# Two layers of attention with an int8 product and routing: int8 products behind the second weighted sum, logits ahead of the context, slots cleared in portions

**Trace summary.** The page is one execution under the profiler, slowest core; times in us unless marked ns, Lnnn a source line. Parts: engine busy times, 40 slices in busy tenths (PEclk is TensorE's granted clock), DMA queues, the critical chain, the costliest instruction groups (busy, mean ns, idle before and its releaser), DMA issues.

```text
span 1323.5 us, 21134 instructions
## 1 busy us (share of the span) xinstructions
PE 1174.9 (89%) x7688; PEld 854.1 (65%) x7704; DVE 905.9 (68%) x1548; ACT 693.2 (52%) x1053; POOL 310.0 (23%) x330
## 2 busy tenths in 40 slices
PE   6887999969999999799899999755499999999996
PEld 4553656536565566466566666344499999999995
DVE  6457887767777877868788877475466666665662
ACT  3443466554655756655645554522354655566461
POOL 6221141414421211412222222132201201110110
PEclk9999899989999999999999999877699999999999
DMA  8113134171330541332342332264657458547710
GB/s 277 61 35 102 28 111 123 61 233 60 102 105 33 153 113 33 105 89 90 88 140 83 90 101 73 50 202 164 210 175 250 158 211 309 192 156 270 275 55 17
DMA packets 84852, 171.49 MB, mean 130 GB/s; under 512 B 9219, under 2 KB 9859, under 8 KB 82720
## 3 DMA queue, kind: packets, MB, share of 16 engines
q1 hardware_dynamic: 80928, 162.20, 38.4%
q0 software_dynamic: 3840, 8.18, 1.7%
HBM read 140.64 MB, written 34.18 MB: 132 GB/s over the span
## 4 chain that ended last, share of the span: by engine, by line
PE 57%; DVE 24%; issue 7%; ACT 4%; DMA 3%; POOL 2%; SPq 1%; DVEq 0%; ACTq 0%; POOLq 0%
PE bank L296 14%; PE bank L298 14%; PE bank L297 14%; DVE negm L1112 7%; PE bank L1646 3%; DVE inv L1168 2%; PE bank L1674 2%; PE bank L1678 2%; DVE c_full L1176 2%; DVE xs L1197 2%; PE bank L1721 2%; SPq L324 1%; PE bank L1603 1%; DMA c_full<-inv_scratch 1%; DVE amax L1217 1%
## 5 line engine op out<-in xcount | busy, mean ns | idle before, releaser
L703 ACT ACTIVATE probs<-bank 128x512 f32<-128x512 f32 x256 | 131.9, 602 | 92.2 <-PE bank L1653 92.1
L1112 DVE TENSOR_REDUCE negm<-bank 128x4 f32<-128x512 f32 x256 | 158.4, 682 | 0.4 <-PE bank L1609 0.4
L296 PE MATMUL bank<-tT_hi,w_hi 128*128 128x256 f32 x512 | 145.7, 285 | 2.0 <-DVE tT_lo L1467 2.0
L297 PE MATMUL bank<-tT_lo,w_hi 128*128 128x256 f32 x512 | 145.7, 285 | 0.0
L298 PE MATMUL bank<-tT_hi,w_lo 128*128 128x256 f32 x512 | 145.7, 284 | 0.0
L296 PE MATMUL bank<-xT_hi,wq_hi 128*128 128x512 f32 x256 | 108.7, 424 | 3.3 <-DVE qT_lo L1155 2.5
L1461 DVE TENSOR_TENSOR w_lo<-w_raw,w_hi 128x2048 fp32r<-128x2048 f32 x32 | 73.3, 2290 | 55.2 <-ACT w_hi L962 55.2
L962 ACT ACTIVATE w_hi<-w_raw 128x2048 fp32r<-128x2048 f32 x32 | 61.2, 1912 | 84.2 <-PE bank L298 84.2
L296 PEld LDWEIGHTS bank<-tT_hi,w_hi 128*128 128x128 f32 x512 | 99.0, 193 | 3.5 <-issue 2.3
L297 PE MATMUL bank<-xT_lo,wq_hi 128*128 128x512 f32 x256 | 100.7, 394 | 0.0
L296 PE MATMUL bank<-w_hi,h_hi 128*128 128x512 f32 x256 | 100.6, 393 | 0.0
(11 more groups left out here) (241 smaller groups left out, 2690.0 us busy)
## 6 DMA issues: line engine op xcount, KB each, us to landing
w_raw<-in_w SPq DMA_DIRECT2D x64, 1024.0 KB, 11.2
c_full<-inv_scratch SPq DMA_DIRECT2D x60, 256.0 KB, 4.6
xa<-in_x SPq DMA_DIRECT2D x32, 256.0 KB, 3.4
xb<-in_x SPq DMA_DIRECT2D x32, 256.0 KB, 2.8
x_scratch<-xs SPq DMA_DIRECT2D x32, 256.0 KB, 2.0
xa<-x_scratch SPq DMA_DIRECT2D x32, 256.0 KB, 3.8
xb<-x_scratch SPq DMA_DIRECT2D x32, 256.0 KB, 3.1
out<-xn SPq DMA_DIRECT2D x28, 256.0 KB, 2.8
```

The source lines that it names most:

```text
L296: nc.tensor.matmul(out, a_hi, b_hi, start=start, stop=False)
L297: nc.tensor.matmul(out, a_hi, b_lo, start=False, stop=False)
L703: a.activation(probs[:, g, :], st_bank[g][:, :], ACT.Exp).then_inc(exp_done, 1)
L1112: v.tensor_reduce(negm[:, j, :, m], r_bank(m, j)[:, :].rearrange("p (g k) -> p g k", g=HPC), AX.X, ALU.max, negate=True).then_inc(max_done, 1)
```

**Timings so far.**

| | us |
|---|---|
| time, median of 3 (lowest to highest) | 1326.08 (1324.26 to 1326.22) |
| the profiled execution's own time | 1325.21 |
| its span in the trace | 1323.5 |
| TensorE matmul busy | 1174.9 (89%) |
| TensorE weight load busy (overlaps) | 854.1 (65%) |
| VectorE busy | 905.9 (68%) |
| ScalarE busy | 693.2 (52%) |
| GpSimd busy | 310.0 (23%) |

**Reference program.**

```python
x = x + _L0_xattn_ref(_layernorm(x), ctx_1024, itok, Wq, Wkv, Wo)   # softmax(q k) v, then Wo
x = x + _L0_ffn_ref(_layernorm(x), rhs)
x = x + _L1_xattn_ref(_layernorm(x), ctx_1024, ctx_1024, ...)
x = x + _L1_ffn_ref(_layernorm(x), w_switch, b_switch, w1, b1, w2, b2)

# _L0_ffn_ref
lhs_scale = absmax(lhs, axis=2) / 127 ; rhs_scale = absmax(rhs, axis=0) / 127
q_lhs = clip(round(lhs / lhs_scale), -127, 127) ; q_rhs = clip(round(rhs / rhs_scale), -127, 127)
return (q_lhs @ q_rhs) * lhs_scale * rhs_scale

# _L1_ffn_ref: each token goes to its best expert, up to `capacity` tokens an expert
routes = softmax(x @ w_switch + b_switch).argmax(-1)
buf = zeros((E * capacity + 1, D)).at[slot].set(x)      # slots that no token takes stay zero
h = relu(buf_e @ w1 + b1) ; y = h @ w2 + b2
out = where(keep, y[slot], x)
```

**Patch.** The two halves of the int8 tail get a bank each for their transposes (the weighted sums' bank for the first, the output bank for the second), and the third and fourth product swap banks. Products 3 and 4 are issued on TensorE behind the second weighted sum. On ScalarE the biased logits and the second query copy come ahead of the four context copies, the first key copy of group 0 ahead of the weight copy, and the split of the second out-projection weight comes later in its group; on VectorE that split and the reciprocal of the rhs scale come later too. The zero rows of the expert slots are issued in four portions at the ends of groups 2 to 5, not all at the start of group 4.

```diff
@@ -221,7 +221,8 @@
         def counts(s):
             return log_bank(s)[:, 2 * NSUB * E:(3 * NSUB + 1) * E]
 
-        f_bank = (st_bank[0], st_bank[1], o_bank, q_bank)
+        z_bank = (pv_bank, o_bank)
+        f_bank = (st_bank[0], st_bank[1], q_bank, o_bank)
 
         def r_bank(m, j):
             return (st_bank[j], (st_bank[2], st_bank[3], pv_bank, q_bank)[j])[m == KC - 1]
@@ -422,10 +423,6 @@
                 if i == 0:
                     sp.wait_ge(wo_done, 1)
                     load(w_stage, chunked(rhs), ld_w["rhs"])
-                if i == 4:
-                    sp.wait_ge(zrow_done, 1)
-                    for n in range(E * RT):
-                        load(slot_tiles[n, :, :], zrow[:, :], slot_zero)
                 if i == 3:
                     sp.wait_ge(rhs_done, KC)
                     load(w_stage, chunked(wqkv1[:, 0:D]), ld_w["wq1"])
@@ -452,6 +449,10 @@
                 if real(O):
                     for j in range(NSUB - 1):
                         bias_rows(O + 1, j)
+                if 2 <= i < 6:
+                    sp.wait_ge(zrow_done, 1)
+                    for n in range(NSUB * (i - 2), NSUB * (i - 1)):
+                        load(slot_tiles[n, :, :], zrow[:, :], slot_zero)
 
             inverse_rows(LAST - 1)
             bias_rows(LAST - 1, NSUB - 1)
@@ -777,7 +778,7 @@
 
                 act.wait_ge(f_T, 2 * s + h + 1)
                 wait(act, f_acc, NSUB * s + 2 * h)
-                a.activation(zT[:, :, :, :].rearrange("p a k t -> p (a k t)"), o_bank[:, :].bitcast(bf16),
+                a.activation(zT[:, :, :, :].rearrange("p a k t -> p (a k t)"), z_bank[h][:, :].bitcast(bf16),
                              ACT.Copy).then_inc(f_T_evac, 1)
 
             def route_copy(s, j):
@@ -844,31 +845,29 @@
                     if int8_tail:
                         quantise(TT, 1)
                     if i == 0:
+                        k_high(1, 0)
                         wo_high(0)
-                    if i == NSUP + 1:
-                        wo_high(1)
                     if mid:
                         c_copy(i, 0)
 
                     if mid:
                         exps(i, 1)
                     if i == 0:
-                        k_high(1, 0)
                         k_high(1, 1)
                     if route_tail:
                         route_copy(TT, 2)
                         route_copy(TT, 3)
-                    if fr and not route_tail:
+                    if fr:
                         q_high(F, 1)
+                    if route_tail:
+                        logits_bias(TT)
                     if int8_tail:
                         z_copy(TT, 1)
+                    if i == NSUP + 1:
+                        wo_high(1)
                     if oo:
                         for m in range(KC):
                             c_high(O, m)
-                    if fr and route_tail:
-                        q_high(F, 1)
-                    if route_tail:
-                        logits_bias(TT)
                     if mid:
                         c_copy(i, 1)
 
@@ -1095,6 +1094,8 @@
                 step(v.tensor_scalar(rscale[:, :], o_bank[:, :], 1e-12, float(np.float32(1) / np.float32(127)),
                                      ALU.max, ALU.mult))
                 dve.sem_inc(rhs_evac, 1)
+
+            def rhs_inverse():
                 step(v.reciprocal(xn[:, 1, :], rscale[:, :]))
 
             def rhs_quantise(k):
@@ -1331,8 +1332,6 @@
                         rhs_columns()
                     if i == 0:
                         wo_low(0)
-                    if i == NSUP + 1:
-                        wo_low(1)
                     if xx:
                         x_stat(X)
                     if oo:
@@ -1345,6 +1344,10 @@
                     if fr:
                         q_low(F, 1)
                         row_max(F, 0)
+                    if i == NSUP + 1:
+                        wo_low(1)
+                    if i == 1:
+                        rhs_inverse()
                     if int8_tail:
                         dequantise(TT, 2)
                         dequantise(TT, 3)
@@ -1574,7 +1577,7 @@
                     wait(pe, max_done, NSUB * KC * s)
                 wait(pe, q_lo_done, KC * s + m)
                 if m == 2 and 0 <= s - 3 < NSUP:
-                    pe.wait_ge(f_deq, NSUB * (s - 2))
+                    pe.wait_ge(f_deq, NSUB * (s - 2) - 1)
                 for k in range(KC):
                     mm = mm3(q_bank[:, :], wq_hi[:, k, cols128(m)], wq_lo[:, k, cols128(m)],
                              xT_hi[:, k, :], xT_lo[:, k, :], k == 0, k == KC - 1)
@@ -1663,6 +1666,8 @@
                     if s == 0:
                         pe.wait_ge(v_evac, B)
                     wait(pe, inv_done, 2 * s)
+                    if 0 <= s - 2 < NSUP:
+                        pe.wait_ge(f_T_evac, 2 * (s - 2) + 1)
                 elif m == 1 and NSUP <= s - 2 < LAST - 2:
                     pe.wait_ge(r_log_evac, s - 2 - NSUP + 1)
                 elif m == 2 and NSUP <= s - 2 < LAST - 2:
@@ -1700,10 +1705,10 @@
             def int8_transpose(s, h):
                 pe.wait_ge(f_z, NSUB * s + 2 * h + 2)
                 if h == 0:
+                    pe.wait_ge(craw_done, KC * (s + 2))
+                else:
                     pe.wait_ge(res_done, NSUB * (s + 1))
-                else:
-                    pe.wait_ge(f_T_evac, 2 * s + 1)
-                bank = o_bank[:, :].bitcast(bf16)
+                bank = z_bank[h][:, :].bitcast(bf16)
                 for r in range(2):
                     for k in range(KC):
                         mm = t.transpose(bank[:, cols128(KC * r + k)], zb[:, r, cols128(k)], identb[:, :])
@@ -1715,7 +1720,7 @@
                     pe.wait_ge(rhs_done, KC)
                 if j < 2:
                     pe.wait_ge(exp_done, HPC * KC * (s + 2) + j + 1)
-                elif j == 3:
+                elif j == 2:
                     pe.wait_ge(q_lo_done, KC * (s + 3) + 2)
                 for k in range(KC):
                     mm = t.matmul(f_bank[j][:, :], zT[:, j % 2, k, :], rq[:, k, :], start=(k == 0), stop=(k == KC - 1))
@@ -1844,11 +1849,12 @@
                         row_scores(F, 0)
                     if i == 1:
                         rhs_spread()
+                    if mid:
+                        weighted(i, 1)
                     if int8_tail:
                         int8_product(TT, 2)
                         int8_product(TT, 3)
                     if mid:
-                        weighted(i, 1)
 
                         scores(i, 2)
                     if route_tail:
```

**Forecast.** TensorE was taken to set the pace where the change acts. Terms 5 + 11 + 5 + 2.5 + 3.4 = 27 us, less some moving into row_max waits, gave 24 us off 1326: 1302 us, range 1291 to 1315.

**Effect.** Run time went down by 2.8%.

The changed kernel takes 1289.28 us (median of 4, 1286.54 to 1291.54) against 1326.15 us (median of 4): a ratio of 0.9723, 95% interval 0.9702 to 0.9745, or 36.9 us less. The profiled execution took 1288.82 us, with a span of 1287.1 us.

A forecast was written before the change was run, and what follows sets the result against it.

The forecast's parts named there:

- Zero rows: Group 4's product wait of 8.1 us on late factors goes; portions may cost the already waiting group 3: 5 us gained.
- Int8 products: Int8 groups: transposes stop waiting for the residual (8.5 us), second weighted sum covers second zT (7.7 us); 11 of 16 us.
- Logits ahead of the context copies: In five groups the weighted sum waits 7.8 us for biased logits; coming ahead of four copies gains 5 us.
- Out-projection weights, split later in group 9: The out-projection weights step out of the way of q_low, a wait of 3.4 us, of which 2.5 us gained.
- The reciprocal of the rhs scale: It leaves the front of row_max on VectorE, whose longest wait is 9.5 us: 3.4 us gained.
- The discount of 3 us: Taken off the 27 us sum, leaving 24 us, because some of the gain moves into row_max waits.
- The way to slower: Portions delay factors in four groups (4 x 8.1 us), reordering gives nothing beyond 20 us: about 1331 us; slower had chance 0.04.

**Why the prediction was right in kind and too small.**

The change made the kernel 36.9 us faster, from 1326.15 to 1289.28 us, because TensorE, which sets the pace of the groups, no longer waits, or waits for less time, where five parts of the change act. Parts put back one at a time show the shares. The int8 products and banks bring 10.1 us in groups 2 to 8. The portions of zero rows bring about 9 us (10.6 us in group 4, less 1.7 us lost in group 3). The logits and query copy ahead of the context copies bring 6.1 to 8.8 us, and the earlier key copy in group 0 some 5 us. The later reciprocal of the rhs scale goes with 2.8 us in group 1; that was not put back on its own.

The forecast was faster by 24 us, 1302 us with a range of 1291 to 1315; the time came out 1.7 us below that range. The step that failed is a term put at nothing: the key copy of group 0, worth some 5 us. Beside it the price of the zero rows was too small, and 3 us were taken off that did not have to be. Step by step:

- **Zero rows: predicted 5 us, measured about 9.** Right were the mechanism and the place: sixteen transfers stand ahead of the softmax factors in the one queue, and with all sixteen issued at once again TensorE waits 8.9 us in group 4. Mis-sized was the price of the wait. After 8.1 us of waiting in the kernel before, TensorE's granted clock was 0.50 of full, the lower of its two levels (1.2 GHz of 2.4), over the 10 us from 290 to 300 us that hold the end of the wait and the work behind it. So the group was 10.0 us longer than an undisturbed one (60.73 against 50.70). That the lower level is the default and that activity releases it is what the Trainium skill says (TensorE: Matmul & The Clock Gate, "What's actually happening"). This trace agrees: the clock was 0.50 in that stretch, of which TensorE worked 3.6 us, and 1.00 in the next 10 us, through all of which it worked. The 3 us that the portions were to cost in the group that already waited was the right kind, measured at 1.7 to 2.3 us.
- **Int8 products: predicted 11 of the 16 us that TensorE waited for the residual and for the second transposed half, measured 10.1 in seven of the eight groups.** Right in size and in mechanism: with order and banks undone the two waits return as 8.5 and 7.7 us. In group 9, the eighth, two traces of the changed kernel differ by 2.7 us, so nothing finer can be said of it. Not foreseen was that the new banks need the new order: with the order alone undone, groups 3 to 5, whose factors come late, lost 9.9 us, against 3.1 us with both undone.
- **Logits ahead of the context copies: predicted 5 us, measured 6.1 to 8.8** in the five routing groups with logits and query copy put back, against two traces of the changed kernel. Right in mechanism, since the wait returns as 7.4 us, and rather too small.
- **Out-projection weights, split later in group 9: predicted 2.5 us, open.** The wait on the low part of the queries there only fell from 3.4 to 2.2 us, and a wait of 1.6 us on the third dequantised product came in beside it. Group 9 got 2.6 us shorter in one trace of the changed kernel and 5.3 us in the other, products included. It was not tried alone.
- **The reciprocal of the rhs scale, moved behind the row maxima: predicted 3.4 us, measured 2.8** as the change of group 1. The wait on the row maxima there went from 9.5 to 6.1 us.
- **The first key copy of group 0: not in the sum at all, and worth some 5 us.** This is the step that failed. The diff moves that copy ahead of the weight copy, the context copy and four exponentials; the forecast read the waits from 120 us on, and this one lies at 65 us. There TensorE waited 3.0 us, and worked 1.6 us longer in the eight matmuls behind it. With the copy alone put back that wait is there again, and group 0 takes 53.0 us against 48.2 us in a trace with the same clock at its start. A further 1.5 us between the two traces of group 0 come from that clock, which no edit reaches: that part is luck.
- **The discount of 3 us** for waits that would move into row maxima was one too many. Outside of group 1 those waits did grow, from 5.8 to 9.0 us (the totals of 15.3 and 15.1 less the longest), but the terms had already been set below their waits (5 of 8, 11 of 16, 5 of 7.8), and the shares measured for zero rows, products, logits and reciprocal have that growth in them: together (28 us or more for these four) they came out above their terms (24.4 us).

Stretch by stretch the two traces differ by 36.4 us where 24 were forecast. Group 0 gave 6.2 us against nothing, group 1 2.8 against 3.4, groups 2 to 9 20.3 against 18.5 (zero rows, products and out-projection), the routing groups and last steps 7.2 against 5, and the 3 us taken off were not lost. The way to slower that was named, portions that delay the factors in four groups as the sixteen transfers did in one, fell short. They delay the load of the factors by 3.6 us in group 4, but groups 4 and 5 stay within 0.8 us of undisturbed ones (49.1 to 49.9 us against 49.1, in the traces that keep portions and new order), and with the old order and banks they are no longer at all (50.7 us). Only group 3, with a weight load in the queue as well, pays.

**What to carry to other kernels.**

Read the waits of the pacing engine over every stretch in which the diff moves an instruction, the first one too: a small reordering in a group that runs once was worth as much here as one in five groups. A wait of several microseconds on TensorE is to be priced with the lower clock that may come behind it, by comparing the whole group with an undisturbed one (10.0 us here for a wait of 8.1, 4.8 us for one of 3.0, while one of 3.5 us left the clock at 1.00). And independent work set ahead of a late input covers any lateness of that input up to its own length, whatever the cause (3.5 us of waiting were left where the factors came latest), so two reorderings can each be worth more while the other is there.

**What the runs showed of the hardware.**

- A 32 KB store behind 16 transfers of 258 KB in the same queue (128 rows of 516 words) held the load that depends on it for 6.4 us, behind four of them and four loads of 256 KB for 5.4 us, against 1.8 us undisturbed.
- After a wait of 3.0 us (group 0 of the kernel before) TensorE's granted clock was 0.72 from 66 to 72 us and eight matmuls took 3.57 us against 2.00 us. A wait of 3.5 us (group 3 of the changed kernel) left the clock at 1.00. So the length of a wait alone does not tell what it costs.
- With the same instructions ahead of it, TensorE's granted clock in the stretch from about 53.5 to 60 us was 0.52, 0.74 or 1.00 in different traces, and group 0 took 49.6, 48.2 or 46.7 us without the key copy's wait.
- Between two traces of one kernel groups 2 and 6 to 8, at a clock of 1.00, repeated to 0.02 us and groups 3 to 5, also at 1.00, to 0.5 us, while group 9 differed by 2.7 us (clock 0.97 and 1.00).
